# An attention and feed-forward kernel: where the h and y transfers are issued, and a pause in GpSimd's sums

**Profiler page.** The page is one execution under the profiler, slowest core; times in us unless marked ns, Lnnn a source line. Parts: engine busy times, 40 slices in busy tenths (PEclk is TensorE's granted clock), DMA queues, the critical chain, the costliest instruction groups (busy, mean ns, idle before and its releaser), DMA issues.

```text
span 1400.5 us, 23209 instructions; the slowest of 8 cores (1378.5 to 1400.5 us)
## 1 busy us (share of the span) xinstructions
PE 1359.0 (97%) x7112; PEld 691.5 (49%) x7112; DVE 878.7 (63%) x1389; ACT 357.5 (26%) x643; POOL 596.0 (43%) x509
## 2 busy tenths in 40 slices
PE   6999999999999999899998999999999999999998
PEld 2476555554564444445554555444444444444443
DVE  0476655445665465656765676756767677777775
ACT  1133222212221111233332334134334112222221
POOL 5004522224321121987889689289999100000000
PEclk9999999999999999999999999999999999999999
DMA  9953954479988998799999978446763896666662
GB/s 138 163 107 73 173 130 112 104 140 195 215 173 186 188 246 133 137 162 170 164 176 149 170 187 178 95 102 177 192 140 106 247 281 187 204 205 199 202 205 79
DMA packets 229864, 230.63 MB, mean 165 GB/s; under 512 B 104432, under 2 KB 191984, under 8 KB 228720
## 3 DMA queue, kind: packets, MB, share of 16 engines
q1 hardware_dynamic: 208144, 158.37, 44.4%
q0 software_dynamic: 21600, 70.79, 30.9%
HBM read 178.52 MB, written 84.15 MB: 188 GB/s over the span
## 4 chain that ended last, share of the span: by engine, by line
PE 85%; DMA 10%; DVE 2%; SPq 1%; issue 1%; POOL 0%; ACT 0%; DVEq 0%; POOLq 0%; ACTq 0%
PE PS L570 31%; PE PS L711 18%; PE PS L522 8%; PE PS L546 7%; PE PS L443 6%; PE PS L435 6%; PE PS L589 4%; PE PS L426 4%; DMA hdram<-hsa 3%; DMA wrow<-wgu 1%; DMA hb<-hdram 1%; DMA wk<-wkt 1%; DMA ytd<-yz 1%; DMA xr<-x 1%; SPq L1547 1%
## 5 line engine op out<-in xcount | busy, mean ns | idle before, releaser
L570 PE MATMUL PS<-ys,w_x 128*128 128x428 bf16 (+1 forms) x1008 | 209.1, 356 | 0.0
L570 PE MATMUL PS<-yraw,wrow 128*128 128x428 bf16 (+1 forms) x672 | 141.3, 358 | 6.2 <-DVE yraw L948 6.2
L570 PEld LDWEIGHTS PS<-ys,w_x 128*128 128x128 bf16 x1008 | 98.2, 97 | 97.2 <-issue 1.1
L522 PE MATMUL PS<-xT,qT 128*128 128x512 bf16 (+3 forms) x640 | 126.1, 350 | 0.0
L808 ACT ACTIVATE sa<-PS 128x428 f32<-128x428 f32 x144 | 71.5, 530 | 201.5 <-PE PS L570 109.0
L546 PE MATMUL PS<-v,ET 128*128 128x512 bf16 x544 | 122.3, 379 | 0.1
L1105 DVE TENSOR_TENSOR hsa<-PS,sa 128x428 bf16<-128x428 f32 x144 | 82.5, 597 | 59.0 <-ACT sa L808 27.2
L570 PE MATMUL PS<-ys,w_r 128*128 128x428 bf16 (+1 forms) x504 | 111.8, 357 | 0.0
L570 PEld LDWEIGHTS PS<-yraw,wrow 128*128 128x128 bf16 x672 | 65.8, 98 | 71.6 <-issue 8.5
L1053 DVE TENSOR_REDUCE nmax<-PS 128x1 f32<-128x128 f32 (+15 forms) x32 | 41.3, 1291 | 90.8 <-PE PS L522 90.8
L589 PE MATMUL PS<-yraw,wrow 128*128 128x428 bf16 (+1 forms) x432 | 85.3, 360 | 3.1 <-DMA wrow<-wgu 3.1
(11 more groups left out here) (149 smaller groups left out, 2259.0 us busy)
## 6 DMA issues: line engine op xcount, KB each, us to landing
wrow<-wgu POOLq DMA_DIRECT2D x54, 512.0 KB, 10.0
hb<-hdram SPq DMA_DIRECT2D x16, 1536.0 KB, 9.7
xr<-x SPq DMA_DIRECT2D x32, 512.0 KB, 5.0
ydram<-xr SPq DMA_DIRECT2D x32, 512.0 KB, 6.1
xd<-ydram SPq DMA_DIRECT2D x32, 512.0 KB, 7.3
out<-xd SPq DMA_DIRECT2D x31, 512.0 KB, 3.0
hdram<-hsa SPq DMA_DIRECT2D x120, 107.0 KB, 7.4
wdx<-wst POOLq DMA_DIRECT2D x12, 896.0 KB, 7.1
```

Source lines behind the costliest of these rows:

```text
L522: mm = e.matmul(bank(c, w), q[:, dc, j * P:(j + 1) * P], xT[(4 * s + c) % NXT][:, dc, 0:w], start=dc == 0, stop=dc == ND - 1)
L570: mm = e.matmul(bank(k, t), wt[:, h, dc, :], y[:, dc, :], start=start and dc == 0, stop=dc == 3, skip_group_check=not start)
```

**Timings so far.**

| what | value |
|---|---|
| time, median of 3 runs | 1415.9 us (1393.68 to 1417.42) |
| profiled execution: its time, its span | 1402.06 us, 1400.5 us (core 2) |
| spans of the 8 cores | 1378.5 to 1400.5 us, granted clock 0.991 to 0.996 |
| busy: TensorE, VectorE, GpSimd, ScalarE | 1359.0, 878.7, 596.0, 357.5 us |
| GpSimd busy between 600 and 1100 us | 414.27 us |
| TensorE's wait for the load of `hb` (L711) | 1.5 us |
| TensorE's wait for VectorE's L958, 297 to 345 us | 2.7 us |
| TensorE idle, 0 to 125 us and 1140 to 1400 us | 11.5 and 6.3 us |

**Computes.**

```python
def attn(x, Wq, Wk, Wv, Wo):          # x: 16 x 2048 x 1024, weights 1024 x 1024
    q, k, v = x @ Wq, x @ Wk, x @ Wv
    s = where(causal, q @ k.T, -inf) / 32
    return softmax(s) @ v @ Wo
def ffn(x, w_gate, w_up, w_down):     # int32 weights, 3072 x 1024, 3072 x 1024, 1024 x 3072
    wg, wu, wd = w_gate / 127, w_up / 127, w_down / 127
    return (silu(x @ wg.T) * (x @ wu.T)) @ wd.T
y = layernorm(x + attn(x, Wq, Wk, Wv, Wo))
out = layernorm(y + ffn(y, w_gate, w_up, w_down))
```

**Patch.** The second and third load of h move from SyncE's to ScalarE's queue. The pieces of y for g = 2 use two tiles `yz` in turn and each is kept one iteration later; those for g = 1 are staged in units 14 to 24, each kept at the start of the next unit, and turned behind the load of x. In an iteration the first store of h is issued before the next piece is turned. GpSimd issues the second group of weight loads before the last two normalisations, and in the chain that follows plain products it stops after three sums until VectorE's sums of y are done; in that chain the loads of `wst` are issued behind those of the next weights. Some `hsa` tiles move, with a wait in `y_sum` for one of them.

```diff
--- before.py
+++ after.py
@@ -60,7 +60,7 @@
 M_ORDER = ("c11", "c22", "c21", "c33", "c12", "c13", "c31", "c32", "c23")
 P_ORDER = ("c11", "c22", "c21", "c12", "c32", "c33", "c13", "c23", "c31")
 RELOADS = 8
-STAGE_UNITS = (13, 14, 15, 16, 17, 20, 21, 22, 23, 24, 25)
+STAGE_UNIT = 14
 D_MM = 7
 D_DVE = 8
 LEAD = 18
@@ -246,14 +246,14 @@
     ysum = [[at(f"ys0{j}", 14 * KB + YB * j, [P, 4, 428], BF16) for j in range(9)],
             [at(f"ys1{j}", (66 * KB + 256 + YB * j) if j < 8 else KB, [P, 4, 428], BF16) for j in range(9)],
             [at(f"ys2{j}", o * KB, [P, 4, 512], BF16) for j, o in enumerate((14, 18, 22, 26, 30, 34, 38, 158, 162))]]
-    yz = [at(f"yz{i}", o * KB, [P, ND, P], BF16) for i, o in enumerate((204, 204, 116))]
+    yz = [at(f"yz{i}", o * KB, [P, ND, P], BF16) for i, o in enumerate((204, 116, 12))]
     FB = 2 * 428 * 4
     CA = [at(f"ca{i}", 118 * KB + FB * i, [P, 2, 428], F32) for i in range(7)]
     CB = [at(f"cb{i}", o * KB, [P, 2, 512], F32) for i, o in enumerate((118, 122, 66, 70, 74, 82, 86))]
     SA = [at(f"sa{i}", 118 * KB + FB * 7 + 1728 * i, [P, 428], F32) for i in range(4)]
     SB = [at(f"sb{i}", o * KB, [P, 512], F32) for i, o in enumerate((78, 80, 138, 42))]
     HSA = [at(f"hsa{i}", o, [P, 428], BF16) for i, o in
-           enumerate((12 * KB, 13 * KB, 93 * KB, 148 * KB + 256, 148 * KB + 256 + 864, 182 * KB, 183 * KB, 206 * KB))]
+           enumerate((165 * KB, 206 * KB + 896, 93 * KB, 148 * KB + 256, 148 * KB + 256 + 864, 182 * KB, 183 * KB, 206 * KB))]
     HSB = [at(f"hsb{i}", o * KB, [P, 512], BF16) for i, o in enumerate((12, 13, 90, 91, 92, 182, 183, 44))]
     wst = [at(f"wst{i}", o * KB, [P, 7, 512], BF16) for i, o in enumerate((5, 158))]
 
@@ -289,7 +289,7 @@
     wst_out = [sem(f"wst_out{i}") for i in range(2)]
     xr_in = [sem(f"xr_in{i}") for i in range(NXR + 1)]
     yt_in = [sem(f"yt_in{i}") for i in range(3)]
-    yz_in = sem("yz_in")
+    yz_in = [sem(f"yz_in{i}") for i in range(2)]
     yz_out = sem("yz_out")
     xd_in = [sem(f"xd_in{i}") for i in range(4)]
     hb_in = [sem(f"hb_in{i}") for i in range(3)]
@@ -855,6 +855,12 @@
                 plain_step(it)
             else:
                 gate_up(it)
+        for slot in range(8):
+            e.wait_ge(h_out[slot], stored(G_OUT * N_A + 1, slot))
+        e.wait_ge(pe_gu, pe_done(NIT - 1, "d3a", 1))
+        e.dma_start(out=hb[1][:], in_=h_dram.ap()[:, :, 256:512]).then_inc(hb_in[1], 16)
+        e.wait_ge(dve_m, m_done(NIT - 1, "c23"))
+        e.dma_start(out=hb[2][:], in_=h_dram.ap()[:, :, 512:768]).then_inc(hb_in[2], 16)
         for blk in range(NBLK):
             e.wait_ge(pe_dn, blk * D_MM + 1)
             if blk >= 2:
@@ -941,6 +947,8 @@
                 e.tensor_tensor(y13r, p3, y13, ALU.subtract).then_inc(dve_y, 1)
             elif op == 8:
                 e.wait_ge(dve_y, base + 8)
+                if g == 2:
+                    e.wait_ge(h_out[0], stored(G_OUT * N_A + 1, 0))
                 e.tensor_tensor(y31, p1, y13r, ALU.subtract).then_inc(dve_y, 1)
             elif op == 9:
                 e.tensor_tensor(p2, p2, q2, ALU.subtract).then_inc(dve_y, 1)
@@ -1428,13 +1436,13 @@
                 x_sums((u + 1) // 4 + 2, ((u + 1) % 4 - 2) * P, ((u + 1) % 4 - 1) * P)
             if u >= LAG:
                 attended(u - LAG)
+        e.wait_ge(et_in[et_buf(NU - 1)], et_loads(NU - 1))
+        load_w(1)
+        load_w3(1)
         norm_scale(NU - 2)
         attended(NU - 2)
         norm_scale(NU - 1)
         attended(NU - 1)
-        e.wait_ge(et_in[et_buf(NU - 1)], et_loads(NU - 1))
-        load_w(1)
-        load_w3(1)
         e.wait_ge(pe_att, NU - 1)
         e.wait_ge(y_out[NXR], x_uses(NU - 2))
         e.wait_ge(yb_out[NXR], x_uses(NU - 2))
@@ -1474,27 +1482,30 @@
                     e.wait_ge(yb_out[x_slot(u)], x_uses(u))
             for op in range(3):
                 w_sum(k, op)
-            if wst_too:
+            if plain(before):
+                e.wait_ge(dve_y, Y_DONE[2 * (k > 2)] - (k > 2))
+            elif wst_too:
                 load_wst(n)
             w_sum(k, 3)
-            if plain(before):
-                e.wait_ge(dve_y, Y_DONE[2 * (k > 2)] - 1)
-            for op in (4, 5):
-                w_sum(k, op)
+            w_sum(k, 4)
+            w_sum(k, 5)
             if k + 1 < KW and not plain(before):
                 e.wait_ge(pe_gu, pe_done(before, "d3a", 1))
                 load_w3(k + 1)
             w_sum(k, 6)
-            if wst_too:
-                load_wst(n + 1)
             if plain(before):
                 e.wait_ge(dve_y, Y_DONE[2 * (k > 2)])
+            elif wst_too:
+                load_wst(n + 1)
             w_sum(k, 7)
             w_sum(k, 8)
             if plain(before):
                 e.wait_ge(pe_gu, pe_done(before, "x31", 1))
                 load_w(k + 1)
                 load_w3(k + 1)
+                if wst_too:
+                    load_wst(n)
+                    load_wst(n + 1)
             for op in range(9, W_OPS):
                 w_sum(k, op)
             if wst_too:
@@ -1512,7 +1523,7 @@
                         ).then_inc(xr_in[sl], 16)
 
         def staged(g, n):
-            return 16 * (sum(PIECES[1:g]) + n)
+            return sum(PIECES[1:g]) + n
 
         def y_piece(n):
             e.wait_ge(yb_out[x_slot(n)], x_uses(n))
@@ -1520,18 +1531,23 @@
                                   ybf_dram.ap()[n * P:(n + 1) * P, :]).then_inc(yt_in[0], 16)
 
         def turn_piece(g, n):
-            r = PIECE[g] + n
+            r, m = PIECE[g] + n, staged(g, n)
             e.wait_ge(yb_out[x_slot(r)], x_uses(r))
-            if staged(g, n):
-                e.wait_ge(yz_out, staged(g, n))
-            e.dma_start_transpose(yz[g][:], ybf_dram.ap()[r * P:(r + 1) * P, :]).then_inc(yz_in, 16)
+            if g == 1 and n:
+                e.wait_ge(yz_out, 16 * m)
+            elif g == 2:
+                e.wait_ge(yz_out, 16 * (m - 1))
+            e.dma_start_transpose(yz[0 if g == 1 else 1 + n % 2][:], ybf_dram.ap()[r * P:(r + 1) * P, :]
+                                  ).then_inc(yz_in[m % 2], 16)
 
         def keep_piece(g, n):
-            e.wait_ge(yz_in, staged(g, n + 1))
-            e.dma_start(out=yt_dram.ap()[g, :, :, n * P:(n + 1) * P], in_=yz[g][:]).then_inc(yz_out, 16)
+            m = staged(g, n)
+            e.wait_ge(yz_in[m % 2], 16 * (m // 2 + 1))
+            e.dma_start(out=yt_dram.ap()[g, :, :, n * P:(n + 1) * P], in_=yz[0 if g == 1 else 1 + n % 2][:]
+                        ).then_inc(yz_out, 16)
 
         def reload(g, dc):
-            e.wait_ge(yz_out, staged(g, PIECES[g]))
+            e.wait_ge(yz_out, 16 * staged(g, PIECES[g]))
             e.dma_start(out=yraw[g][:, dc, :], in_=yt_dram.ap()[g, :, dc, 0:P * PIECES[g]]).then_inc(yt_in[g], 16)
 
         def transpose(u):
@@ -1554,6 +1570,8 @@
         for u in range(NXR):
             load_x(u)
         for u in range(NU):
+            if 0 < u - STAGE_UNIT <= PIECES[1]:
+                keep_piece(1, u - STAGE_UNIT - 1)
             transpose(u)
             if u == NU - 3:
                 load_x(NU - 2)
@@ -1563,16 +1581,14 @@
                 load_x(NU - 1)
             if u >= NXR:
                 store_y(u - NXR)
+            if NXR <= u < NU - 3:
+                load_x(u)
             if LEAD <= u < GSTEPS:
                 y_piece(u - LEAD)
             if u == GSTEPS - 2:
                 y_piece(PIECES[0] - 1)
-            if u - 1 in STAGE_UNITS:
-                keep_piece(1, STAGE_UNITS.index(u - 1))
-            if u in STAGE_UNITS:
-                turn_piece(1, STAGE_UNITS.index(u))
-            if NXR <= u < NU - 3:
-                load_x(u)
+            if 0 <= u - STAGE_UNIT < PIECES[1]:
+                turn_piece(1, u - STAGE_UNIT)
         e.wait_ge(pe_sc, NU)
         for dc in range(4):
             reload(1, dc)
@@ -1631,9 +1647,9 @@
             o = m_order(it)
             if it >= 1:
                 store_h(it - 1, m_order(it - 1)[8])
+            store_h(it, o[0])
             if 1 <= it <= PIECES[2]:
                 turn_piece(2, it - 1)
-            store_h(it, o[0])
             if it in (N_A - 3, N_A - 2):
                 reload(2, 4 * (it - N_A + 3))
             if it == N_A + 2:
@@ -1656,8 +1672,8 @@
                 load_wd(12)
                 load_wd(13)
             store_h(it, o[3])
-            if 1 <= it <= PIECES[2]:
-                keep_piece(2, it - 1)
+            if 1 < it <= PIECES[2]:
+                keep_piece(2, it - 2)
             if it == L:
                 e.wait_ge(pe_gu, pe_done(L, "r13", 1))
                 load_wd(15)
@@ -1682,10 +1698,10 @@
             if it == L:
                 load_wd(20)
             store_h(it, o[7])
+            if it == PIECES[2]:
+                keep_piece(2, it - 1)
         store_h(L, "c23")
         load_wd(19)
-        load_h(1)
-        load_h(2)
         load_y(2)
         load_y(3)
         for blk in range(NBLK):
```

**Predicted.** TensorE was taken as the bound, busy 1359 of 1400.5 us. Removed waits of 22.3 us plus about 5 from restarts gave 27, less 3 to 5; slowest core near 1380, median set at 1386, range 1368 to 1402 us.

**Outcome.** Change in run time: +2.5%.

| | before | after |
|---|---|---|
| median | 1406.66 us (1393.68 to 1417.42, 4 runs) | 1427.79 us (1426.17 to 1438.1, 4 runs) |
| ratio | | 1.0247, 95% interval 1.0161 to 1.0332 |
| profiled execution, span of its slowest core | 1402.06 us, 1400.5 us | 1428.56 us, 1426.1 us |
| spans of the cores | 1378.5 to 1400.5 us | 1392.9 to 1426.1 us |

The kernel became slower by about 2.5%; whether by more than 2% the interval leaves open.

What follows compares the result with a forecast made beforehand.

Steps and rivals of the forecast that it cites:

- The step that failed is the sum: Adding TensorE's removable waits on the profiled core: 8.8 + 6.2 + 3.1 + 1.5 + 2.7 = 22.3 us.
- The waits for stores of h: TensorE's waits of 6.6 and 2.2 us, put down to stores stuck on SyncE's queue; all 8.8 us should go.
- The pause against the 8.90 us sum: TensorE's 6.2 us wait for one VectorE sum, slow beside a working GpSimd; pausing GpSimd should remove it.
- The price of the `wst` loads: First wst loads stand behind three wrow loads, so GpSimd's sums and next chain start later: 3 to 5 us lost.
- The early `wrow` loads: TensorE's 3.1 us wait for wrow should go because those loads are issued some 12 us earlier.
- The h loads on ScalarE's queue: TensorE's 1.5 us wait for hb, in the stretch of staging and x loads, should go.
- The faster restarts: After a wait TensorE runs four matmuls in 1.63 instead of 0.89 us; three such restarts give back about 5 us.
- The strongest way to slower: wst lands some 20 us late, weights' sums lag TensorE, h loads crowd out wd: 1420 us; slower by over 2%, 0.05.

**Why the prediction was wrong.**

- **The time.** 1386 us was forecast, 1368 to 1402 as the range; 1427.79 us was measured, at a ratio of 1.0247 to the kernel before. The forecast counted the waits that the change aims at and took the new order of SyncE's transfers in attention as free.
- **Main cause.** SyncE's new order in attention, in which pieces of y are turned behind the load of x and kept ahead of the softmax's transpose. The kernel before with only this new staging of y for g = 1 took 1419.2 us where the kernel before took 1393.5. SyncE's wait for the turned piece, itself behind the load of x and so behind the store of y, stands ahead of the transpose of the softmax: TensorE's waits for that transpose go from 0.0 to 6.9 us per core, 20.5 on the slowest. With the order inside the unit alone put back in the changed kernel, that wait is gone on every core and the kernel took 1412.0 us; what remains of the loss comes from the parts below. On the slowest core the change sent one transpose 19 us later than before, behind three loads of weights from GpSimd; its issue took 18.45 us and TensorE stood 18.70.
- **The step that failed is the sum**, which had this reordering as a gain of 2.7 us and at no cost. It said that TensorE's wait for VectorE's `tk`, "in the stretch of staging and x loads, should go too"; the same wait rose from 2.4 to 7.3 us per core, since VectorE now stands for late loads of x (29.5 us on the slowest core between 290 and 470 us, against 2.9 before). The profile before gave the warning: TensorE busy 114.89 of 115 us there and the DMA share 0.92, with the transposes, the loads of x and the stores of y all issued by SyncE in one order.
- **The waits for stores of h.** The forecast put 8.8 us on stores stuck behind a piece of y that was turned at 599.30 and kept at 618.01 us, and said: "Keeping it one iteration later, with two tiles, should remove all 8.8 us." Missed. With this staging and the early `wrow` loads as the only changes, waits for `hsa` and the sums behind it were 4.0 us per core, 16.2 on the slowest; before they were 2.4, with 8.8 on the core that the forecast read. The kernel took 1404.0 us against 1395.9. The reading was wrong: in the kernel before, 7.6 of the 8.8 us hung on two stores that were issued at 605.16 and 737.39 us, ahead of the piece kept at 618.01 and of the next one kept at 758.67, and that took 23.84 and 22.77 us to land. In a new timeline six stores stand 25.01 us in their own issue, with no wait of SyncE before them. Why they are slow stays open; in that stretch loads of weights from GpSimd take 60.2% of the DMA engines' time.
- **The pause against the 8.90 us sum.** With the pause in GpSimd's chain the wait of 6.2 us is gone on all cores, as forecast, and the sum takes 1.04 us beside an idle GpSimd where it took 8.90 beside a busy one. But with the early `wrow` loads and the g = 2 staging and no pause it was also gone, on six of eight cores, and there the sum took 1.14 to 2.77 us beside a busy GpSimd. So 8.90 us is not the fixed price of a busy GpSimd, and how much the pause itself is worth stays open. The Trainium skill, GPSIMD Engine Reference, section "Specifications", says that GpSimd's SBUF interfaces are shared with VectorE, with contention for VectorE instructions with two SBUF inputs; 1.04 against 8.90 us agrees.
- **The price of the `wst` loads.** "3 to 5 us" back was the right mechanism, a little small: waits for GpSimd's sums rose from 0.2 to 5.5 us per core, and to 8.1 once the other losses were undone. Putting those loads back between the sums, with the pause kept, gave 8.6 us (1409.3 to 1400.7 us).
- **The early `wrow` loads** removed their wait (1.5 us per core before) on every core, as forecast.
- **The h loads on ScalarE's queue.** The wait for `hb` fell from 3.0 to 0.2 us per core, as forecast, and 4.0 us of wait for ScalarE's copy `dT` came in its place: one issue took 11.44 us on ScalarE. The forecast saw only the earlier issue. The Trainium skill, DMA: Bandwidth & Descriptors, section "Issuing engines are not separate DMA queues", says that issuing from several engines saves only the time it takes to initiate the DMA, which is usually small relative to the DMA itself. It is not small in this case: 11.44 us, where the two loads took a median of 25.1 us from issue to landing.
- **The faster restarts.** The forecast gave 5 us back for matmuls that run slowly after a wait (four in 1.63 instead of 0.89 us). No run isolates this term; TensorE's waits rose from 28.1 to 41.1 us per core, so there were not fewer restarts to gain from.
- **The other side.** The strongest way to slower named 1420 us, by late sums and crowded `wd` loads. That it lies close to the measured time is luck: the sums did lag, but TensorE's waits for `wds` were 0.6 us per core, and the larger part, in attention, was not in it.

**What to carry to other kernels.**

Where one queue issues everything in program order, write down for each transfer what it waits for, and see which urgent transfer stands behind it: here waits for a piece needed much later, 4.4 us each on average on the slowest core, delayed transposes that TensorE needed at once. A queue that runs late also meets other traffic at another place: the transpose that used to go ahead of the loads of weights went behind them. Taking waits from a profile as the sum of a gain is half the work; in a stretch where TensorE has no idle time at all, a reordering has nothing to win and can cost. Before a late store is put down to the queue, compare its issue with its landing. An issue put on an engine that computes takes that engine's time, and a load put behind a large one in a queue arrives after it.

**What the runs showed of the hardware that was not expected.**

An issue of a DMA held its engine far longer than it mostly does (0.3 to 0.6 us for a load or store on SyncE, a median of 1.39 us for a transpose of the softmax) when the DMA engines were near full: 11.44 us on ScalarE for a load of 1.5 MB, 18.45 and 13.09 us for transposes on SyncE right behind three loads of 512 KB from GpSimd, 25.01 us for six stores. The transpose issued in 18.45 us landed 23.8 us after its start, against a median of 4.0.

One VectorE sum of two tiles in SBUF took 1.04 us beside an idle GpSimd, 8.90 to 8.98 us beside a busy one on ten cores of two kernels, and 1.14 to 2.77 us beside a busy one on six others.

TensorE's granted clock was 1.00 between 460 and 466 us, 0.70 from 466 to 490 us, in which it stood 18.70 us for that transpose, 0.63 over the next 8 us and 1.00 again after that. Its 24 matmuls behind the wait took 8.11 us, where 22 of the same kind took 4.91 us before it; part of the time it was at the lower of its two levels, 1.2 and 2.4 GHz.
